# Graph layer on one core: raw source tiles in groups 4 to 27 and 40 to 47, last weights loaded at the end of the edge loop

### Which function is being tuned?

```python
# x [3125,256], 50000 edges (src, dst sorted by dst, edge_weight)
xn = layernorm(x)
h = einsum('ni,hio->hno', xn, W)                     # 4 heads x 64
e = leaky(attn_src[:, src] + attn_dst[:, dst]) * edge_weight
e_exp = exp(e - max(e))
alpha = e_exp / (segment_sum(e_exp, dst) + 1e-10)
gnn = segment_sum(h[:, src] * alpha, dst)            # the edge loop
x = x + gnn + linear_attention_mix(xn)               # W_qkv, W_out, b_out
w = layernorm(x) @ wr + br
idx = top_k(w, 1562)[:1561]                          # the last stage
x = x + layernorm(x); x[idx] += (gelu(ln[idx] @ w1 + b1) @ w2 + b2) * w[idx]
```

### What does the change do?

There are still 32 raw tiles. Before, they were the groups 4 to 35; now they are the groups 4 to 27 and 40 to 47, so groups 28 to 35 gather all eight tiles and groups 40 to 47 gather seven. A function tells the raw tile of a group, and every engine's loops are cut anew at the borders. The load of the source rows is cut in two. SyncE issues the last stage's weights behind the lists of the last group; before, it issued them ahead of the lists of group 40.

```diff
+RAW_EARLIER = 24
+RAW_AGAIN = 40
...
+    def raw_tile_of(g):
+        if RAW_FROM <= g < RAW_FROM + RAW_EARLIER:
+            return g - RAW_FROM
+        if RAW_AGAIN <= g < RAW_AGAIN + RAW - RAW_EARLIER:
+            return g - RAW_AGAIN + RAW_EARLIER
+        return None
...
-                looped(sp, 1, RAW_LOOPS + 2, step)
+                looped(sp, 1, LOOPS - 1, step)
+                unrolled(step, TAIL)
                 sp.wait_ge(S["raw_turned"], RAW)
                 for tile, array in loads:
                     sp.dma_start(tile, array).then_inc(S["late_weights_loaded"], 16)
-                looped(sp, RAW_LOOPS + 2, LOOPS - 1, step)
-                unrolled(step, TAIL)
...
-            looped(gp, 1, 1 + RAW_LOOPS, step, TILES - 1)
-            looped(gp, 1 + RAW_LOOPS, LOOPS - 1, step, TILES)
-            unrolled(step, TAIL)
+            looped(gp, 1, 1 + RAW_EARLIER // LISTS, step, TILES - 1)
+            looped(gp, 1 + RAW_EARLIER // LISTS, LOOPS - 2, step, TILES)
+            looped(gp, LOOPS - 2, LOOPS - 1, step, TILES - 1)
+            for g in TAIL:
+                step(g, g % LISTS, TILES if raw_tile_of(g) is None else TILES - 1)
...
-                r = g - TURNED_AT
+                r = raw_tile_of(g + 3)
...
-                if 0 <= r < RAW:
+                if r is not None:
                     turn_raw(r)
...
-            looped(act, 1 + TURNS, RAW_LOOPS, step, ("raw",))
-            unrolled(step, range(RAW_LOOPS * LISTS, (RAW_LOOPS + 1) * LISTS))
-            looped(act, RAW_LOOPS + 1, LOOPS - 1, step, ())
+            unrolled(step, range((1 + TURNS) * LISTS, (2 + TURNS) * LISTS))
+            looped(act, 2 + TURNS, LOOPS - 3, step, ())
+            unrolled(step, range(RAW_AGAIN - LISTS, RAW_AGAIN))
+            looped(act, LOOPS - 2, LOOPS - 1, step, ("raw",))
             unrolled(step, TAIL)
...
-            looped(dve, 1 + TURNS, RAW_LOOPS, raw_step, add_mix)
-            for g in range(RAW_LOOPS * LISTS, (RAW_LOOPS + 1) * LISTS):
+            for g in range((1 + TURNS) * LISTS, (2 + TURNS) * LISTS):
                 step(g, g % LISTS, add_mix)
-            looped(dve, RAW_LOOPS + 1, LOOPS - 1, step, add_mix)
+            looped(dve, 2 + TURNS, LOOPS - 3, step, add_mix)
+            for g in range(RAW_AGAIN - LISTS, RAW_AGAIN):
+                step(g, g % LISTS, add_mix)
+            looped(dve, LOOPS - 2, LOOPS - 1, raw_step, add_mix)
```

More of the change, by code:

```diff
@@ L74, in gps_layer @@
     assert EREST % TILES == 0 and D == HF == 256 and NB % BODY == 0 and QK == P
-    RAW_LOOPS = RAW // LISTS
-    TURNED_AT = RAW_FROM - 3
-    assert RAW % LISTS == 0 and RAW % BATCH == 0 and 1 + TURNS <= RAW_LOOPS < LOOPS - 2
+    assert RAW % BATCH == 0 and RAW_EARLIER == (1 + TURNS) * LISTS - RAW_FROM + LISTS and RAW_AGAIN == (LOOPS - 2) * LISTS
+    assert RAW_AGAIN + RAW - RAW_EARLIER < NG
+    def raw_tile_of(g):
[4 more added lines that the diff above has]
+        return None
     SLOTS = -(-KK // P)
@@ L327, in _ @@
                 sp.dma_start(x[:, 0:1, :], x_in[0:P, :].rearrange("(b p) c -> p b c", p=P)).then_inc(s_x[0], 16)
-                sp.dma_start(srow, src_in[RAW_FROM * GE:(RAW_FROM + RAW) * GE].rearrange("(g j) -> g j", j=GE)).then_inc(S["src_rows_loaded"], 16)
+                for lo, group, count in ((0, RAW_FROM, RAW_EARLIER), (RAW_EARLIER, RAW_AGAIN, RAW - RAW_EARLIER)):
+                    sp.dma_start(srow[lo:lo + count, :], src_in[group * GE:(group + count) * GE].rearrange("(g j) -> g j", j=GE)).then_inc(S["src_rows_loaded"], 16)
                 load_weights(sp, 0)
@@ L448, in _ @@
                 gp.sem_inc(S[name], c)
-            gp.wait_ge(S["src_rows_loaded"], 16)
+            gp.wait_ge(S["src_rows_loaded"], 32)
             gp.tensor_copy(srow7, srow.rearrange("g (p k) -> g p k", k=TILES)[:, :, TILES - 1]).then_inc(S["src_column_steps"], 1)
@@ L730, in _ @@
                         make_pair(i * BODY + s)
-                        if s == BLOCKS[(g - MADE_AT) % LISTS][0] and 0 <= r < RAW:
+                        if s == BLOCKS[(g - MADE_AT) % LISTS][0] and r is not None:
                             project_raw(r)
@@ L736, in _ @@
                         mix(i * BODY + s)
-                if not MADE_AT <= g < MADE_AT + TURNS * LISTS and 0 <= r < RAW:
+                if not MADE_AT <= g < MADE_AT + TURNS * LISTS and r is not None:
                     project_raw(r)
@@ L927, in step @@
                 act.activation(exq, e, ACT.Exp, bias=negR[:, p:p + 1]).then_inc(S["exp_ready"], 1)
-                r = -1 if g is None else g - TURNED_AT
-                if "raw" in side or 0 <= r - 2 < RAW:
+                if "raw" in side or g is not None and raw_tile_of(g + 1) is not None:
                     take_raw_rows(q)
@@ L932, in step @@
                     split_sums((q - 1) % LISTS)
-                if "raw" in side or 0 <= r - 1 < RAW:
+                if "raw" in side or g is not None and raw_tile_of(g + 2) is not None:
                     take_rawT()
@@ L952, in step @@
                     take_pairs(q)
-                if "raw" in side or 0 <= r < RAW:
+                if "raw" in side or g is not None and raw_tile_of(g + 3) is not None:
                     norm_raw()
@@ L1410, in step @@
                     one_hots(g if g is None else g + 1, (q + 1) % LISTS, n2)
-                    if g is not None and RAW_FROM <= g + 1 < RAW_FROM + RAW:
+                    if g is not None and raw_tile_of(g + 1) is not None:
                         gathers = TILES - 1
```

### Where does the old version spend its time?

How to read it: one execution, slowest core, us unless ns; L and a number is a source line. 1 busy time by engine, 2 the same in 40 slices (tenths; PEclk the granted TensorE clock), 3 DMA queues, 4 the chain that set the end, 5 groups by cost and what they waited for, 6 DMA issues and landing times.

```text
span 721.9 us, 12141 instructions
## 1 busy us (share of the span) xinstructions
PE 554.4 (77%) x2946; PEld 453.8 (63%) x2947; DVE 450.4 (62%) x1144; ACT 224.0 (31%) x746; POOL 436.8 (61%) x469
## 2 busy tenths in 40 slices
PE   6885778888888888789888958887772005999996
PEld 4752656777777777667766646665551005799995
DVE  6977656666667756667766747776668976121211
ACT  2563112223233333222323212221123790233331
POOL 7767677777777767467576775777772903411111
PEclk9997789989889888989989987898878555699998
DMA  9783454544445444344444574554530055200000
GB/s 291 192 251 103 107 141 136 140 130 130 133 128 135 135 119 122 97 127 117 109 135 121 135 231 134 137 139 126 132 102 0 0 192 188 75 17 16 23 16 22
DMA packets 65316, 86.31 MB, mean 120 GB/s; under 512 B 30933, under 2 KB 45269, under 8 KB 65249
## 3 DMA queue, kind: packets, MB, share of 16 engines
q0 software_dynamic: 20064, 55.37, 28.0%
q1 hardware_dynamic: 44001, 29.32, 14.6%
q10 hardware_dynamic: 1184, 0.79, 0.4%
HBM read 73.88 MB, written 11.55 MB: 118 GB/s over the span
## 4 chain that ended last, share of the span: by engine, by line
PE 32%; POOL 18%; DVE 17%; issue 17%; DMA 6%; DVEq 4%; ACT 4%; ACTq 1%; POOLq 0%; SPq 0%
POOL G L480 15%; PE ps L759 7%; PE ps L618 7%; PE ps L775 6%; DMA G<-htab,srcr 5%; DVE msg L1237 3%; DVEq L311 3%; POOL xnT L504 2%; PE ps L711 2%; PE ps L538 2%; PE ps L696 2%; DVE statr L1155 1%; DVE oh L1251 1%; DVE ps L1232 1%; PE ps L672 1%
## 5 line engine op out<-in xcount | busy, mean ns | idle before, releaser
L480 POOL DMA_INDIRECT G<-htab,srcr x360 | 345.1, 959 | 144.7 <-issue 112.1
L618 PE MATMUL ps<-msg,oh 128*128 128x260 f32 x784 | 204.5, 419 | 14.7 <-DVE msg L1237 8.9
L618 PEld LDWEIGHTS ps<-msg,oh 128*128 128x128 f32 x784 | 166.5, 215 | 47.9 <-issue 17.8
L1237 DVE TENSOR_TENSOR msg<-G,ps 128x1024 f32<-128x1024 f32 x98 | 115.3, 1218 | 24.9 <-ACT ps L927 24.8
L926 ACT ACTIVATE msg<-et,negR 128x32 f32<-128x32 f32 x49 | 15.8, 321 | 290.1 <-DVE ps L1232 289.6
L1251 DVE TENSOR_TENSOR oh<-ps,dmod 128x512 f32<-128x512 f32 x96 | 61.9, 686 | 1.6
L519 POOL DMA_INDIRECT out<-G,late x13 | 12.6, 971 | 79.3 <-DVE G L1597 79.3
L594 PE MATMUL ps<-ad,ohT 128*128 x584 | 43.9, 206 | 18.7 <-DVE ohT L1200 10.4
L759 PEld LDWEIGHTS ps<-xnT,late 128*128 128x128 f32 x416 | 54.1, 211 | 2.5 <-ACT xnT L1021 2.0
L759 PE MATMUL ps<-xnT,late 128*128 128x128 f32 (+1 forms) x416 | 54.6, 293 | 1.2 <-ACT xnT L1021 1.2
L594 PEld LDWEIGHTS ps<-ad,ohT 128*128 128x128 bf16 x584 | 39.8, 167 | 23.5 <-issue 22.2
(11 more groups left out here) (251 smaller groups left out, 826.8 us busy)
## 6 DMA issues: line engine op xcount, KB each, us to landing
dstb<-dstu_d SPq DMA_DIRECT2D x49, 256.0 KB
G<-htab,srcr POOLq DMA_INDIRECT x360
htab<-hst SPq DMA_DIRECT2D x25, 130.0 KB, 4.4
htab<-acc SPq DMA_DIRECT2D x5, 650.0 KB, 6.4
out<-x SPq DMA_DIRECT2D x4, 640.0 KB
late<-in_L_ffn_w SPq DMA_DIRECT2D x4, 512.0 KB
x<-in_x SPq DMA_DIRECT2D x2, 640.0 KB, 9.5
x<-in_x SPq DMA_DIRECT2D x2, 512.0 KB, 7.2
```

The source lines that it names most:

```text
L480: gp.indirect_dma_start(G[:, q % RING, k, :], None, htab, bass.IndirectOffsetOnAxis(ap=srcr[:, q, k:k + 1], axis=0)).then_inc(s_g[q % RING ...
L618: m = pe.matmul(sums_of(p), oh[:, p, k, :], msg[:, k, :], start=(k == 0), stop=(k == TILES - 1))
L1237: dve.tensor_tensor(msg[:, tiles, 0:HF].rearrange("p k (h o) -> p k h o", h=HEADS), G[:, q % RING, tiles, 0:HF].rearrange("p k (h o) -> p ...
```

### How long did it take before?

| what | before |
|---|---|
| runs | 723.04, 729.05, 729.22 us; median 729.05 |
| profiled execution | 723.71 us, span 721.9 us |
| granted TensorE clock, mean | 0.843 |
| busy: TensorE / VectorE / GpSimd / ScalarE | 554.4 / 450.4 / 436.8 / 224.0 us |
| table gathers (line 480) | 360, busy 345.1 us, 959 ns each |
| first and last running maximum of a group after the first (line 1232) | 80.7 and 542.9 us |
| chain that ended last, by engine | PE 32%, POOL 18%, DVE 17%, issue 17%, DMA 6% |

### What happened to the run time?

The edit hardly moved the run time (-0.4%).

The changed kernel took 723.18 us (median of 20 runs, 721.27 to 726.92) against 726.54 us for the kernel before (20 runs, 721.24 to 732.62): ratio 0.996, 95% interval 0.9943 to 0.9977. In a second set of runs the same kernel gave 0.9979 (0.9952 to 1.0007), which taken alone leaves no change possible. So the medians say faster by 0.2 to 0.4%, 1.4 to 3.4 us. Medians in this document are over all runs, and the ratios come from the fast runs alone, so the two needn't agree exactly. The one profiled execution took 726.69 us (span 724.9), more than that of before (723.71). Two single traces show this difference with the wrong sign, and have to be read by stretches.

The account below looks back on a forecast made before the run. GpSimd's gathers and TensorE were taken to bound the edge loop in turn. 4 us lost early and 6 returned late gave 729 less 2; the profiled 723.7 pulled it to 726.5 us, 718 to 734 in 8 of 10.

Parts of the forecast that it names:

- The early groups: Groups 28 to 35 gain an eighth gather and lose raw work: 9.8 to about 10.3 us each, 4 us longer.
- The late groups: Groups 40 to 47 lose one gather of 1.25 us each and gain a raw tile: 6 us returned.
- the five groups without mixing: Those of groups 40 to 47 without mixing products go from 10.3 to about 9.3 us; three that mix win about 0.3 each.
- way to slower: Late groups: TensorE with the raw tile over 10.3 us, nothing comes back, stall loses 2 us recovery: 735 us; slower by over 1%, 0.11.
- It moves and costs the same: The weights' load, moved to the loop's end, still stalls gathers before the last two groups; its cost is carried over whole.
- The 8.4 us of the forecast: The weights' load holds the gathers back 8.4 us once; faster groups behind it win some 2 us back.

Follow-up runs that it names:

- another start of the program: 16 in place of 12 idle matmuls at the start, in the kernel with the raw tiles moved alone (728.46 us) and in the changed kernel (725.31 us).

### Why the total was right and its steps were not

The forecast was 2 us less (726.5 us from 729.05, range 718 to 734), and the kernel became 3.4 us faster in one set of runs and 1.4 us in another. The 729.05 us were the median of three runs, 2.5 us above that of twenty, so that the measured 723.18 us lie 3.3 us under the forecast. The forecast had three terms: groups 28 to 35, with eight gathers in place of seven, would take 4 us more; groups 40 to 47, with one gather fewer, would give back 6 us; the weights' load, moved, would cost what it cost before. The first had the right sign and was too large, and the other two were wrong. That the total came out near is luck: the errors cancelled.

**The main cause.** What makes the changed kernel faster is the new place of the weights' load, not that of the raw tiles. With the raw tiles moved alone, and the load left in the middle of the loop, the kernel took 728.28 us, ratio 1.0046 (1.0024 to 1.0068): slower. Taking the burst of the load out of the middle was then worth 3.1 us in the same rounds when the load was spread over eight earlier groups (725.16 us). It was worth 3.15 us with the load at the end, in other rounds and with another start of the program (728.46 and 725.31 us). In the traces the groups 36 to 40, where the load stood, took 44.8 and 44.9 us in the kernel before and 42.0 to 43.8 in the changed one, and this is the only stretch behind group 28 that got clearly shorter. With the raw tiles left early, the load moved to the end gave 723.85 us, ratio 0.9986 (0.996 to 1.0012), no clear change. The whole change gave 0.996 (0.9943 to 0.9977) and 0.9979 (0.9952 to 1.0007), and these intervals overlap with that one: that the late raw tiles add anything to the load's move isn't shown. The split load of the source rows and the new borders of the loops came with the moved raw tiles in every run and weren't timed apart.

**The early groups.** The term was 8 x 0.5 = 4 us. Between the running maxima of the groups 28 and 36 the three traces with the raw tiles early took 77.2 to 77.4 us, the seven without them there 78.6 to 81.4, mean 79.8: 2.5 us more. What the forecast left out is that raw work runs up to three groups ahead: the groups 24 to 28 lost part of it, and went from 45.0 to 43.8 us in the changed kernel. Net some 1.3 us, not 4.

**The late groups, where the forecast failed.** It had the five groups without mixing go from 10.3 to 9.3 us. The groups 40 to 46 took 60.45 us with 49 gathers and 60.49 us with 41. A raw tile cost 1.4 us of TensorE in the forecast, its projection averaged over the whole kernel. In this stretch it took 2.0 us:

```profile
464.81:525.30 60.49, 9.24 (x24) 6.05 (x24) 0.83 0.46 119
```
```profile
464.81:525.30 60.49, 2.97 (x12) 1.40 (x12) 0.83 0.46 119
```

These are the same stretch of the changed kernel for the projection alone (9.24 us over six tiles, 1.54 each) and for the turning alone (2.97 over six, 0.50 each), which the sum had left out. TensorE rose from 47.0 to 53.1 us of 60.5, and GpSimd waited 10.9 us for buffers. The rise is half of the 12.2 us of raw work, mostly because the sums of the messages took less time (the same count, before and then after, 467 and 416 ns each; why isn't known):

```profile
L618 PE MATMUL ps<-msg,oh 128*128 128x260 f32 x96 | 29.0, 467 | 3.4 <-DVE msg L1237 3.4
L629 PE MATMUL ps<-msg,oh 128*128 128x260 f32 x96 | 24.7, 416 | 0.0
```

So the price of a raw tile doesn't fill the stretch by itself. The chain of waits through these groups was 67.8% gathers before. After, the gathers' line had 6.8% of it, and it ran through TensorE (four lines with 29.7% together), VectorE, ScalarE and the issue time between them:

```profile
by line: issue 18.9%; PE ps L629 12.5%; PE ps L707 9.9%; DVE msg L1248 8.0%; POOL G L489 6.8%; DVEq L320 6.0%; PE ps L722 5.1%; ACT hst L900 4.2%; DVE oh L1262 3.6%; DVE ps L1243 2.9%; DVE acc L1253 2.4%; PE ps L715 2.2%; ACT G L926 1.8%; P
```

The limit had changed hands, from the gathers to the chain of the other engines, of which TensorE has the largest part. The test by itself: dropping the eight late raw tiles from the kernel with the load in the middle left it at 728.57 us, beside 728.28. The forecast named this as its way to slower, the late groups bound by TensorE so that nothing comes back. That is what happened, at 10.1 us per group, and only the load kept it from showing.

**The load, where it failed again.** "It moves and costs the same" was wrong on both sides. The 8.4 us of the forecast were the whole way of one gather from issue to landing; gathers on the same chain that didn't meet the weights took 2.8 to 4.4 us, so the load adds some 4 to 6 us to it. In the middle, with raw tiles early, the burst makes the logits wait 7.24 us. The groups 36 to 40 took 44.8 us with the burst and 40.5 without, and the next six groups 60.3 with it ahead of them and 62.65 without (one trace). Of 4.3 us, 2.4 come back; the reading, which no run tests, is that TensorE has time to spare there, while the gathers bind, and uses it to catch up. With the raw tiles late, the groups 36 to 40 took 43.18 and 47.69 us with the burst. Without it they took 41.98 to 43.80 with the load at the end and 43.12 with the load spread. The next six took 59.2 to 60.6 us in all six of these traces. So nothing comes back there, but a loss in the groups 36 to 40 shows in one trace of two, and the 3 us that were timed aren't found in the other. At the end the load costs some 1.2 us, and the last group's clock hides it. Here are the last three stretches of the changed kernel, and of the kernel with the load in the middle:

```profile
525.30:537.64 12.34, 5.81 (x39) 4.58 (x39) 6.85 (x17) 2.42 (x9) 9.29 (x11) 0.94 0.82 289
537.64:545.53 7.89, 6.38 (x34) 5.26 (x33) 5.87 (x15) 2.15 (x8) 2.76 (x9) 0.66 0.11 31
545.53:553.40 7.87, 3.90 (x17) 3.09 (x17) 5.64 (x12) 3.86 (x15) 0.00 (x0) 1.00 0.00 1
```
```profile
527.28:536.88 9.60, 5.77 (x39) 4.57 (x38) 6.99 (x17) 2.42 (x9) 7.16 (x9) 1.00 0.39 103
536.88:546.04 9.16, 7.68 (x34) 6.17 (x33) 5.86 (x14) 2.15 (x8) 5.03 (x11) 0.63 0.21 59
546.04:555.47 9.43, 5.46 (x17) 4.18 (x17) 5.64 (x12) 3.86 (x15) 0.00 (x0) 0.82 0.00 1
```

The burst makes the first 2.7 us longer (DMA share 0.82, 289 GB/s). In the second the gathers have landed and 1.3 us come back. The two together took 19.9 to 20.2 us in the three traces with late raw tiles and the burst at the end, and 18.8 to 19.0 in the three without it there. In the third stretch TensorE runs at the full granted clock, 1.00 against 0.82, and its 16 sums of the last group take 3.76 us in place of 5.32; another 1.6 us. This follows neither the load's place nor the raw tiles alone. The last group took 7.9 us in all traces with late raw tiles and the load at the end (three), or with neither (the two of the kernel before and the one with 24 raw tiles). It took 9.4 to 9.6 us in all four that had only one of the two. So about half of the 3 us between the raw tiles moved alone and the changed kernel is the clock of one group. What follows the reciprocal is equal within 0.5 us in the two kernels shown. Spreading the load over eight groups gave 725.16 us, no better than the burst at the end: it saves the 1.2 us, and has the slow last group. The Trainium skill, DMA: Bandwidth & Descriptors, section SWDGE vs HWDGE vs iDMA, says that transfers issued by GpSimd and by SyncE use the same DMA engines, which take turns between their queues. The rows above agree: the engines moved 289 GB/s in the stretch with the burst and 119 in the groups 40 to 46, and the gather that met it took 7.31 us to land.

**What stays open.** The traces of the changed kernel sum to 251.6, 254.9 and 255.2 us from group 24 to the reciprocal, those of the kernel before to 255.0 and 255.2. That is 1.2 us in the mean against 1.4 to 3.4 us timed; the spread among traces of one kernel is as large as the effect. How the gain divides between the middle and the end is known to 1 or 2 us, no better. The traces also differ ahead of all this: the first running maximum comes at 69.9 to 76.9 us. In the trace of the raw tiles moved alone, 4.5 of the 4.9 us over the trace of before lie ahead of group 24, where the two kernels do the same work but for the split load of the source rows. That the clock stands high for the last group in some kernels and lower in others is seen, and its cause wasn't tried.

### What carries over to other kernels?

A gather saved is worth time only in groups where, after adding what replaces it, the gathering engine still ends last: price the replacement in that stretch, with all its parts (here 2.0 us of TensorE for 1.25 us of GpSimd), and not by the kernel's average. A burst on the DMA engines has a price that depends on what stands behind it: here some 3 us timed in the middle of the loop with the raw tiles late (half of it the clock of the last group), no more than could be told from noise with them early (1.2 us by the medians), and some 1 us shortly before the loop's end. Where two halves of a change are judged, time each alone. Here one was slower by itself and the other undecided, and the pair, though faster than the kernel before, isn't shown to be faster than the second half alone.

### What did the runs show of the hardware?

TensorE's granted clock moves between its two levels, 1.2 and 2.4 GHz, in the loop; its mean over the changed kernel's profiled execution is 0.842 of the higher. Six stretches of 6 us of this trace show 0.72, 0.71, 1.00, 0.93, 0.79, 1.00, one after another (start, length, busy TensorE, clock, DMA share, GB/s):

```profile
100.00:106.00 6.00, 2.83 (x15) 0.72 0.54 128
106.00:112.00 6.00, 6.00 (x21) 0.71 0.52 139
112.00:118.00 6.00, 5.30 (x34) 1.00 0.61 157
118.00:124.00 6.00, 3.21 (x21) 0.93 0.38 100
124.00:130.00 6.00, 6.00 (x25) 0.79 0.57 151
130.00:136.00 6.00, 5.30 (x37) 1.00 0.57 159
```

Which group meets a low stretch differs between executions and kernels: the six groups 40 to 46 had 0.83 in two traces of the changed kernel and 0.86 in the third, and took 60.49, 60.63 and 59.24 us. Four more idle matmuls at the start of the unchanged kernel gave a median 0.25% higher (interval -0.03 to +0.54%). In its trace, the steps from group 6 to 7 and from 7 to 8 took 10.41 and 10.65 us in place of 8.50 and 9.66, in code that was the same. The clock was 1.00 in both traces in the first of these steps, and 0.68 in place of 0.82 in the second. The Trainium skill, TensorE: Matmul & The Clock Gate, section Part 1: The HAM clock gate, says that the clock has these two states and that the point of the change against the kernel's work varies from run to run; the traces here agree.

A gather that meets a plain load of 2.3 MB on the DMA engines lands late: the gathers on the chain that ended last took 2.8 to 4.4 us from issue to landing in the trace of before, and 8.40 us where they met the load.

For a kernel that lives between the levels, a difference of 0.3% between two versions needs more than one trace, and the ratio of many runs, before a cause is put to it.
